# Four DMA transposes issued together in one chunk of a loop, and the weight gathers moved one chunk on

### What is the reference?

```python
x = layernorm(x + attn(x, Wq, Wk, Wv, Wo))        # x1, 2048 rows of 1024 on each core
sel = argmax(softmax(gelu(x[:, -1] @ Wp1 + bp1) @ Wp2 + bp2))
w1, w2 = W1[sel], W2[sel]                         # 1024x2048 and 2048x1024, gathered by index
h = gelu(x @ w1 + b1[sel])
out = (h @ w2 + b2[sel]) @ Wo + bo
x = layernorm(x + 0.3 * out)
```

### Which lines change?

The four transposes of super-chunk 0, which stood one each behind the residual loads of chunks 6 to 9, are issued together behind the load of chunk 8. The W2 gathers, two per iteration in iterations 8 to 14, are issued in iterations 9 to 14, so that iteration 8 has no gather; four instead of two are left for after the loop, and their wait is for the last transpose of TensorE instead of the last output matmul.

```diff
@@ gpsimd, gathers(i)
                 if 4 <= i < 8:
                     load_w1(2 * i - 8)
                     load_w1(2 * i - 7)
-                elif 8 <= i < 15:
-                    load_w2(2 * i - 16)
-                    load_w2(2 * i - 15)
+                elif i >= 9:
+                    load_w2(2 * i - 18)
+                    load_w2(2 * i - 17)
@@ gpsimd, after the loop
-            eng.wait_ge(s["p_ps"], p_o(NO - 1, 1) + 1)
-            load_w2(14)
-            load_w2(15)
+            eng.wait_ge(s["t_ps"], NT)
+            for f in range(12, 16):
+                load_w2(f)
@@ sync
-            def transposes(sc, t0=0, t1=4):
+            def transposes(sc):
 
-                for tc in range(t0, t1):
+                for tc in range(4):
                     eng.dma_start_transpose(x1t3[:, :, 128 * tc:128 * (tc + 1)],
                                             vx[4 * sc + tc][:, 0:1024]).then_inc(s["xt"], 16)
@@ sync, loop over the residual loads
                 eng.dma_start(xr[i % 3], d["xres"][128 * i:128 * (i + 1), :]).then_inc(s["xr%d" % (i % 3)], 16)
-                if 6 <= i < 10:
+                if i == 8:
 
                     eng.wait_ge(s["t_ps"], T_AT["rt", 1] + 1)
-                    transposes(0, i - 6, i - 5)
+                    transposes(0)
```

### What does the profiler show before the change?

One profiled execution on the slowest core, in us unless ns is written; L12 is line 12 of the kernel. 1 busy time (PEld: TensorE's weight loads), 2 busy tenths in 40 slices (PEclk: granted clock), 3 DMA queues, 4 the chain that ended last, 5 costly groups with the idle time before them and its releaser, 6 DMA issues.

```text
span 683.7 us, 12562 instructions; the slowest of 8 cores (659.8 to 683.7 us)
## 1 busy us (share of the span) xinstructions
PE 612.6 (90%) x4283; PEld 316.1 (46%) x4283; DVE 329.8 (48%) x774; ACT 303.8 (44%) x472; POOL 152.7 (22%) x203
## 2 busy tenths in 40 slices
PE   1799999999996996884589899999999999999995
PEld 0355655445544563553345544444444444444442
DVE  5186887788897576664367640016001600160006
ACT  0233334655555565764457653415323542253224
POOL 4000100222123223564326610404000500050000
PEclk9999999999996698988679999999999999999998
DMA  8963493333003001899996690302030304030003
GB/s 144 162 111 49 70 153 46 45 45 45 3 13 113 1 3 32 176 111 138 90 136 123 127 185 2 62 0 94 1 61 1 123 1 62 1 123 1 1 0 154
DMA packets 33293, 48.03 MB, mean 70 GB/s; under 512 B 19648, under 2 KB 19664, under 8 KB 32848
## 3 DMA queue, kind: packets, MB, share of 16 engines
q0 software_dynamic: 9136, 23.09, 22.9%
q1 hardware_dynamic: 24096, 24.15, 16.6%
HBM read 57.71 MB, written 8.39 MB: 97 GB/s over the span
## 4 chain that ended last, share of the span: by engine, by line
PE 75%; DMA 7%; DVE 5%; ACT 4%; issue 3%; SPq 3%; DVEq 2%; POOL 0%; ACTq 0%; POOLq 0%
PE p L648 16%; PE p L673 16%; PE p L413 13%; PE p L685 8%; PE p L377 6%; PE p L529 5%; DMA xr<-xres 4%; DMA cf<-bp 3%; PE p L428 2%; SPq L326 2%; PE p L511 1%; ACT qfT L758 1%; PE p L471 1%; PE p L500 1%; PE p L481 1%
## 5 line engine op out<-in xcount | busy, mean ns | idle before, releaser
L648 PE MATMUL p<-x1T,wproj 128*128 128x512 bf16 x512 | 111.5, 379 | 0.0
L673 PE MATMUL p<-wo_h,pre 128*128 128x512 bf16 x512 | 111.2, 379 | 0.0
L413 PE MATMUL p<-wproj 128*128 128x512 bf16 x480 | 108.5, 379 | 0.0
L1188 DVE SCALAR_TENSOR_TENSOR xr<-p,feat 128x1024 f32<-128x1024 f32 x8 | 9.8, 1225 | 190.6 <-PE p L685 190.6
L673 PEld LDWEIGHTS p<-wo_h,pre 128*128 128x128 bf16 x512 | 50.1, 98 | 60.4
L648 PEld LDWEIGHTS p<-x1T,wproj 128*128 128x128 bf16 x512 | 49.8, 98 | 60.9 <-issue 1.1
L413 PEld LDWEIGHTS p<-wproj 128*128 128x128 bf16 x480 | 47.0, 98 | 53.7
L246 POOL TENSOR_SCALAR_AFFINE_SELECT att<-att 128x512 bf16<-128x512 bf16 x64 | 49.3, 794 | 96.9 <-ACT att L768 96.8
L706 ACT CAST vx<-p 128x512 bf16<-128x512 f32 x64 | 37.4, 589 | 66.9 <-PE p L413 65.8
L855 ACT ACTIVATE wo_h<-p,cf 128x512 bf16<-128x512 f32 x64 | 42.8, 687 | 48.3 <-PE p L648 48.3
L979 DVE TENSOR_TENSOR feat<-xn 128x2048 bf16<-128x2048 bf16 x47 | 60.5, 1286 | 0.5 <-issue 0.5
(11 more groups left out here) (186 smaller groups left out, 806.0 us busy)
## 6 DMA issues: line engine op xcount, KB each, us to landing
xr<-xres SPq DMA_DIRECT2D x16, 512.0 KB
out<-qfT SPq DMA_DIRECT2D x15, 512.0 KB, 2.6
wproj<-xo POOLq DMA_DIRECT2D x16, 256.0 KB, 6.8
wproj<-xw POOLq DMA_DIRECT2D x16, 256.0 KB, 3.8
wproj<-wv POOLq DMA_DIRECT2D x4, 512.0 KB, 17.8
wo_h<-wo POOLq DMA_DIRECT2D x1, 2048.0 KB, 19.4
xn<-wo POOLq DMA_DIRECT2D x2, 1024.0 KB, 13.7
pre<-wk SPq DMA_DIRECT2D x4, 256.0 KB, 5.2
```

The source lines that it names most:

```text
L413: ins = eng.matmul(vb[n % 3], x[:, 128 * k:128 * (k + 1)], wv3[:, k, 512 * w:512 * (w + 1)], start=(k == 0), stop=(k == 7))
L648: ins = eng.matmul(g, W1E[:, 2048 * k + 128 * ft:2048 * k + 128 * (ft + 1)], x1t3[:, k, :], start=(k == 0), stop=(k == 7))
L673: ins = eng.matmul(g, W2E[:, 1024 * f + 128 * dt:1024 * f + 128 * (dt + 1)], HSB[:, 512 * f:512 * (f + 1)], start=(f == 0), stop=(f == 15))
```

### How long did it take before?

| | us |
|---|---|
| time, median of 3 runs (lowest to highest) | 686.21 (683.88 to 691.51) |
| profiled execution, its own time | 685.22 |
| its span, slowest core (core 3) | 683.7 |
| span of core 1, the fastest of that execution | 659.8 |
| first W2 matmul (L673) on core 3 / on core 1 | 426.41 / 402.46 |
| VectorE's waits for `xres` loads in L1072, core 3 | 22.9 in 3 waits |

### Did it help?

Change in run time: -3.1%.

| | before | after |
|---|---|---|
| time, us, median of three runs | 686.21 (683.88 to 691.51) | 665.52 (664.46 to 667.63) |
| ratio to before, 95% interval | | 0.969 (0.959 to 0.979) |
| span of core 3, profiled execution | 683.7 | 661.3 |
| fastest and slowest core, span | 659.8 and 683.7 | 656.1 and 663.8 |
| residual of chunk 6 to residual of chunk 9 (L1072), core 3 | 307.81 to 354.17: 46.36 | 303.59 to 330.26: 26.67 |

What follows compares the result with a forecast made beforehand. The prediction took the slowest core to be bound by SyncE's DMA queue in chunks 6 to 10. 686.2 - 19.6 = 666.6 us, with perhaps another 1 us from chunks 6 and 7, gave 665.5 us; range 658 to 681.

Steps and rivals of the forecast that it cites:

- a saving of 19.6 us in chunks 6 to 9: Attention loop, load 7 to load 10: core 3 needs 45.56 us, core 1 25.95; the 19.6 us difference is saved.
- about 1 us more: Chunks 6 and 7: removing their transposes may give another 1 us beyond the main saving.
- SyncE is held ahead of them: Chunks 6 to 10, core 3: loads 8 and 9 stand behind held transposes, one for 16.52 us; VectorE waits 9.07 us.
- the whole loss on late residual loads: Chunks 6 to 10: late residuals delay VectorE, then TensorE's output matmuls; 19.6 us lost, all on the path to the end.
- the four alone: Just after load 8: the four transposes, with no gathers beside them, move in about 5 to 7 us.
- the slack of load 9: Behind the four transposes: load 9 is wanted only two chunks after its issue, so even one held transpose is hidden.
- the late gathers: After the loop: two more gathers, about 2.5 us of issue, counted 0 because the hidden layer leaves over 20 us.
- The way to the other side: Chunk 8: gathers still drain, four transposes held 10 to 16 us each, load 9 about 28 us late, about 695 us; slower 0.05.

### Why was the prediction right?

The forecast was 665.5 us, from a saving of 19.6 us in chunks 6 to 9 and about 1 us more; measured were 665.5 us (664.5 to 667.6), 3.1% less than before by the ratio. That the two agree to a tenth is luck: on core 3, the slowest before, the span fell by 22.4 us (683.7 to 661.3), and another core, core 0, is now the slowest at 663.8. The cause and its price held; the steps that did not are named below.

**The main cause.** DMA transposes and weight loads in flight together slow each other in the shared DMA engines. Before, one transpose stood behind each of four residual loads, and on the slowest core (core 3) each met gathers of W1 or W2. SyncE's queue was then held 10.73, 16.52 and 10.94 us on single transposes, and the residual loads between them came late (timelines of SyncE and VectorE before; the row of 16.52 us starts at 316.84):

```profile
304.65 10.73 SPq L326 DMA_TRANSPOSE x1T<-vx  x1
315.48 1.27 SPq L341 DMA_DIRECT2D xr<-xres  x1
335.93 10.94 SPq L326 DMA_TRANSPOSE x1T<-vx  x1
```

```profile
323.42 1.22 DVE L1072 TENSOR_TENSOR xr<-xr,p 128x1024 f32<-128x1024 f32 x1 [7.70 <-DMA xr<-xres]
```

Load 7, issued at 304.22 behind chunk 6's transpose, let VectorE go on only at 323.42, load 8, issued at 315.48 behind the next transpose, at 340.86. VectorE waited 7.70 and 9.07 us for the two, with TensorE behind it. On core 1 of the same execution the transposes fell into gaps between the gathers and no load came late. From 303 to 304 us, for example, its DMA packets are those of SyncE's queue alone (no line of GpSimd's queue in the view):

```profile
DMA packets 716, 0.30 MB, mean 302 GB/s; under 512 B 684, under 2 KB 684, under 8 KB 716
q1 hardware_dynamic: 716, 0.30, 112.7%
```

After the change four transposes together took 9.31 us on core 3, and no residual of the stretch waited for its load. The proof is the reverse experiment: with the transposes left one behind each of four loads, but no weight gather issued in iterations 6 to 9, single transposes of chunks 7 to 9 took 1.22 to 1.24 us on all eight cores and the kernel took 667.1 us, 2.6% less than before.

The DMA queues show it in packets. Below are three answers (packets, MB, share of the 16 engines' time; q1 is SyncE's queue, q0 GpSimd's). Core 3 before, 320 to 330 us, one transpose among gathers:

```profile
q1 hardware_dynamic: 784, 0.23, 74.8%
q0 software_dynamic: 321, 0.81, 59.3%
```

Core 3 before, 426.6 to 434 us, four transposes of the next block alone:

```profile
q1 hardware_dynamic: 4224, 1.05, 71.7%
```

Core 3 after, 312 to 319.4 us, where most of the four moved transposes run:

```profile
q1 hardware_dynamic: 2768, 1.16, 110.9%
q0 software_dynamic: 36, 0.11, 9.5%
```

A SyncE packet took 0.748 x 10 us x 16 / 784 = 153 ns beside the gathers (117 ns without ten packets of a residual load among the 784), 20 ns alone (0.717 x 7.4 x 16 / 4224) and 47 ns in the new place (1.109 x 7.4 x 16 / 2768, with some packets of a residual load among them), where only 36 gather packets came by. The Trainium skill ("DMA: Bandwidth & Descriptors", Queues, rings and completion order) says that each DMA engine turns between its queues packet by packet. The trace agrees that both queues' packets ran side by side: by that, a 250-byte packet can stand behind one of 2.5 KB each turn.

**The size.** The forecast took 19.6 us from the difference between the slowest and the fastest core of one execution (load 7 to load 10: 45.56 against 25.95 us). On the slowest core the stretch from the residual of chunk 6 to that of chunk 9 went from 46.36 to 26.67 us: 19.69 us. All eight cores now need 26.2 to 26.9 us. A core that ran the same program without the stall was a better measure than a sum of waits: VectorE's two waits are 16.8 us. The other 2.9 us are likely the lower TensorE clock (0.74 against 0.96 granted from 310 to 356 us), which no run separates.

**What was named too narrowly.** The forecast let the loads be late because SyncE is held ahead of them. On core 3 loads 7, 8 and 9 went out only 0.1, 1.6 and 3.2 us after their buffers came free, but 19.2 to 25.4 us passed from issue to addition, against 10.7 to 11.5 on core 1: most of the delay came behind the issue. Of load 7's 128 packets of 4 KB, issued at 304.22, 118 started at 312 us or later, after packets of chunk 6's transpose that had been coming since 296. The forecast also put the whole loss on late residual loads. That holds for the four cores 3, 4, 5 and 7; cores 1 and 2 lost nothing. On cores 0 and 6 VectorE waited for no load in the stretch, and they still lost 10 to 13 us; there TensorE stood between two like matmuls for nothing that the profile names (timeline of PE, core 0 before):

```profile
306.79 0.19 PE L500 MATMUL p<-pre,qfT 128*128 128x65 bf16 x1
313.83 0.57 PE L500 MATMUL p<-pre,qfT 128*128 128x65 bf16 x7 [6.85 <-issue]
```

After the change no core shows such a stop over 1.5 us between 286 and 372 us, so the same move removed both forms of the loss, and the total came out right.

**What was left.** The forecast gave the four alone 5 to 7 us; they held the queue 6.5 to 9.3 us, which cost nothing. But the slack of load 9 was put too high: it was to be wanted two chunks (some 17 us) after its issue, so that even one held transpose would be hidden. It was wanted 10.3 to 11.5 us after its issue on the eight cores, and a residual load took 3.8 us to land in the run with no weight gather issued in iterations 6 to 9. The gap was also tight: on core 3 gathers sent 28 packets from 310 to 311 us, 14 from 313 to 314, one from 314 to 321 and 12 from 321 to 322, and the transposes' packets filled it from 313 to 321. The forecast counted 0 for the late gathers; from the residual of chunk 9 to the first W2 matmul core 3 took 72.24 us before and 73.57 after, core 7 71.38 and 71.45. It allowed 1 us for chunks 6 and 7; core 3 gained 3.5 us from the residual of chunk 4 to that of chunk 6 (23.47 to 19.98), core 1 lost 2.7 (19.99 to 22.71), and no run explains that difference.

**The way to the other side** was to be four transposes held 10 to 16 us each. With the transposes put together and the gathers left in the same iteration, the four were held 9 to 16 us in all, load 9 came late by up to 7.4 us, and the kernel was still 1.9% faster than before in its four shortest runs (667.9 to 674.1 us) and 1.0% by the median of all ten (679.1). So the price, some 50 us of holds in a row, was over three times too high. The likely reason, argued and not shown: transposes in a row meet one pair of gathers, where transposes a chunk apart meet a new pair each. With the gathers shifted alone the kernel took 679.1 us beside 685.9 for the kernel before on that chip, 0.8% less by the ratio of the runs. Each half leaves some meetings, and the two together leave almost none.

### What carries over to other kernels?

Give a DMA transpose of many small packets a stretch in which no weight load is in flight, and look at the packets, not at the issue: traffic issued one iteration earlier may still be draining. A load written behind a transpose in the same queue inherits its delay, so put the loads that are needed soon ahead of it, and count as slack the time from the next one's issue to its use, less its time to land. Where cores run the same program and only some meet a stall, the fastest core of one execution shows what it is worth.

### What did the runs show of the hardware that had not been expected?

**Both kinds slow down, not only the small packets.** With only the gathers shifted, core 0 from 314 to 323 us had a transpose, residual load 8 and the W1 gathers of the iteration before (the DMA queues of that stretch: packets, MB, rate or share):

```profile
DMA packets 541, 0.44 MB, mean 49 GB/s; under 512 B 460, under 2 KB 460, under 8 KB 541
q1 hardware_dynamic: 462, 0.16, 66.3%
q0 software_dynamic: 79, 0.29, 61.6%
```

The 16 engines moved 49 GB/s, against 142 GB/s on core 3 from 426.6 to 434 us before, with four transposes alone. A gather packet took 0.616 x 9 x 16 / 79 = 1.12 us, against 0.30 us where gathers ran almost alone (core 1 before, 305 to 309 us, 216 GB/s); a packet of SyncE's queue took 207 ns, or 141 ns without eleven packets of the residual load. Two kinds of packets that take turns, each at its own pace, would not by that alone fall under the slower of the two rates; what lowers the total was not found.

**TensorE can stop on "issue" when this happens.** Stops of 6.6 to 10.7 us appear on core 0 and core 6 before and on cores 0 and 3 with only the gathers shifted; none over 2 us appears after the change, or with no weight gather issued in iterations 6 to 9. During the 10.66 us stop (317.54 to 328.20) no packet of the instruction queues landed between 314 and 323 us, and one of queue 8 came between 323 and 326 us. In all the traces nine stops of this kind, of 1.9 to 10.7 us, lie between 286 and 372 us, and each ended 1.2 to 1.6 us after a 16 KB packet of queue 8 had landed. The Trainium skill ("Runtime: NRT & Kernel Launch", Instruction fetch mechanics) says that each engine refills its instructions by DMA in 16 KiB blocks while it executes. The traces fit a late refill, since such a packet comes ahead of every restart by nearly the same time; but no run was made that tests it, so this stays an inference.
